# A fused gated decoder block: attention steps reordered around the router, context sums as matmuls, two chunks added by GpSimd

**Profile.** How to read it: one execution, slowest core, us unless ns; L and a number is a source line. 1 busy time by engine, 2 the same in 40 slices (tenths; PEclk the granted TensorE clock), 3 DMA queues, 4 the chain that set the end, 5 groups by cost and what they waited for, 6 DMA issues and landing times. The chain is left out here.

```text
span 735.2 us, 15212 instructions
## 1 busy us (share of the span) xinstructions
PE 616.2 (84%) x4293; PEld 502.1 (68%) x4293; DVE 453.4 (62%) x1831; ACT 333.5 (45%) x1046; POOL 318.1 (43%) x549
## 2 busy tenths in 40 slices
PE   2979988797997889787789995288798798999997
PEld 1757766675776667566577884177565687888886
DVE  3566666565576656667554331889873787575754
ACT  2646555565546556554445563255543121322221
POOL 6244446465465646545557453326663342000000
PEclk9999999999999999999999998589999899999999
DMA  8109800001000000000112211401100000000000
GB/s 254 21 5 336 290 23 9 30 6 34 1 11 26 7 29 5 27 1 13 38 45 80 74 48 53 147 28 38 36 1 1 0 1 15 2 0 14 1 15 15
DMA packets 33730, 32.71 MB, mean 44 GB/s; under 512 B 3516, under 2 KB 25437, under 8 KB 33666
## 3 DMA queue, kind: packets, MB, share of 16 engines
q1 hardware_dynamic: 26578, 24.81, 11.3%
q0 software_dynamic: 2432, 4.77, 1.8%
q10 hardware_dynamic: 4656, 2.36, 1.1%
HBM read 17.59 MB, written 14.79 MB: 44 GB/s over the span
## 5 line engine op out<-in xcount | busy, mean ns | idle before, releaser
L505 ACT ACTIVATE ARENA<-ARENA,NEGM 128x128 f32<-128x128 f32 (+1 forms) x256 | 114.1, 447 | 140.3 <-DVE NEGM L594 140.3
L653 POOL TENSOR_SCALAR ARENA<-ARENA,RCP 128x128 f32<-128x128 f32 (+1 forms) x256 | 110.6, 449 | 151.7 <-DVE RCP L616 151.7
L1334 PE MATMUL bank<-XT,SPLITS 128*128 (+1 forms) x384 | 99.8, 410 | 8.0 <-DVE ARENA L1262 8.0
L1334 PEld LDWEIGHTS bank<-XT,SPLITS 128*128 128x128 f32 x384 | 72.6, 195 | 23.3 <-DVE ARENA L1262 8.8
L1388 ACT ACTIVATE ARENA<-bank 128x512 f32<-128x512 f32 x64 | 38.2, 598 | 106.0 <-PE bank L1334 105.7
L594 DVE CUSTOM_DVE_ANT_0 ARENA<-bank,MB 128x128 f32<-128x128 f32 (+1 forms) x256 | 76.0, 351 | 15.5 <-PE bank L328 13.1
L305 PE MATMUL bank<-SPLITS 128*128 128x256 f32 x384 | 64.3, 304 | 12.7 <-DVE SPLITS L559 9.9
L305 PEld LDWEIGHTS bank<-SPLITS 128*128 128x128 f32 x384 | 50.9, 194 | 33.6 <-issue 25.2
L328 PE MATMUL bank<-ARENA 64*128 64x128 f32 (+1 forms) x512 | 60.6, 356 | 13.9 <-ACT ARENA L456 13.9
L357 PE MATMUL bank<-ARENA 128*64 128x256 f32 (+1 forms) x512 | 56.9, 343 | 13.3 <-DVE ARENA L512 13.2
L616 DVE RECIPROCAL RCP<-RSUM 128x4 f32<-128x4 f32 x64 | 11.4, 178 | 91.2 <-ACT ARENA L505 90.4
(11 more groups left out here) (280 smaller groups left out, 1210.2 us busy)
## 6 DMA issues: line engine op xcount, KB each, us to landing
slots<-WT SPq DMA_DIRECT2D x1, 8320.0 KB, 30.6
RAW<-slots SPq DMA_DIRECT2D x39, 65.0 KB, 1.9
W1RAW<-in_L_ffn_W SPq DMA_DIRECT2D x8, 256.0 KB, 2.7
CS<-in_ctx SPq DMA_DIRECT2D x8, 128.0 KB, 2.5
X<-in_x ACTq DMA_DIRECT2D x4, 256.0 KB, 11.4
ARENA<-answers SPq DMA_DIRECT2D x4, 256.0 KB, 5.2
W1RAW<-in_L_ffn_w_gate SPq DMA_DIRECT2D x8, 128.0 KB, 2.1
W1RAW<-in_L_ffn_w_up SPq DMA_DIRECT2D x8, 128.0 KB, 2.1
```

The costliest lines, as they stand in the source:

```text
L505: act.activation(SP[k][:, c:c + w], SP[k][:, c:c + w], ACT.Exp, bias=NEGM[k][:, i:i + 1], scale=-1.0, accum_out=RSUM[k][:, i:i + 1]).then_ ...
L653: last = pool.tensor_scalar(SP[k][:, c:c + w], SP[k][:, c:c + w], RCP[k][:, i:i + 1], 1.0, ALU.mult, ALU.mult)
L1334: l = pe.matmul(bank[:, :], l_[:, wc], r_[:, ds(c * W, W)], start=n == 0, stop=n == 2)
```

**Timings so far.**

| what | value |
|---|---|
| median time of three runs | 735.12 us |
| profiled execution's own time | 736.98 us |
| its span in the profile | 735.2 us |
| busy: PE, DVE, ACT, POOL | 616.2, 453.4, 333.5, 318.1 us |
| one batch of the first attention, from one 128x512 split of operands (L559) to the next, 185.10 to 228.90 us | PE 37.91, DVE 27.30, ACT 23.88, POOL 23.72 us busy |
| 455.00 to 475.30 us, answers to the first maximum of unit 0 | PE 3.77, DVE 13.88, ACT 2.05, POOL 5.81 us busy; granted TensorE clock 0.59 |
| 475.30 to 540.00 us, most of the attention units | PE 52.38, DVE 53.66, ACT 33.70, POOL 35.36 us busy |
| 600.00 to 735.00 us, the mixture | PE 127.83, DVE 86.96, ACT 34.29, POOL 8.94 us busy |

**Computes.**

```python
# reference(), cut: x and ctx are (8, 256, 128); D = 128
x = x + tanh(g_xattn[0]) * L0_xattn(layernorm(x), ctx, ctx)   # 16 heads of 64, causal, 256 x 256 scores, Wq Wk Wv Wo
x = x + tanh(g_ffn[0])   * L0_ffn(layernorm(x))               # router of 8 experts, top 2, silu(a) * g, 256 wide
x = x + tanh(g_xattn[1]) * L1_xattn(layernorm(x), ctx)        # one head of 128: causal self-attention, attention
                                                              # to ctx, then relu feed-forward of 512, layernorm each
x = x + tanh(g_ffn[1])   * L1_ffn(layernorm(x))               # router of 8 experts, top 2, silu(g) * u, 256 wide
...
def L0_ffn(x):
    logits = xf @ Wr + br
    topk_val, topk_idx = top_k(logits, 2)
    scores = softmax(topk_val)
    h = einsum('nd,edh->enh', xf, W1) + b1[:, None, :]
    a, g = split(h, 2, axis=-1)
    out_e = einsum('enh,ehd->end', silu(a) * g, W2) + b2[:, None, :]
    return sum(gathered(out_e, topk_idx) * scores)
```

**Modification.** In the first attention: the context's sum over tokens, formerly a reduction on VectorE and a broadcast, becomes two matmuls of the context with ones into the bank of the value projection, copied once by VectorE. The router's rows are turned together with the probabilities of head pair 4, in the fourth quarter of the same banks, and copied with them by VectorE, so that ScalarE's own copy goes (it stays for the last batch). The logits follow the values of head pair 4. The projection of the batch before's head pair 5 moves ahead of the first scores of a batch; the bias rows move from head pair 5 to 2 and the normalisation from 4 to 5.

Behind the routed feed-forward, chunks 2 and 3 of the answers are added by GpSimd, and their statistics and the normalisation of unit 1 follow the maximum of unit 0. Three operations on constants go ahead of the first addition, ScalarE runs one exponential on a constant ahead of the decoder, and it copies both banks of turned probabilities in the attention units instead of one.

```diff
...
@@ -127,8 +126,8 @@
         NEGM = [sb(f"NEGM{i}", [128, 4]) for i in range(2)]
         RSUM = [sb(f"RSUM{i}", [128, 4]) for i in range(2)]
         RCP = [sb(f"RCP{i}", [128, 4]) for i in range(2)]
-        PT = [ARENA[:, 3584 + 384 * i:3968 + 384 * i] for i in range(2)]
-        OT = [ARENA[:, 4352:4608], ARENA[:, 5632:5888]]
+        PT = [ARENA[:, 3584 + 512 * i:4096 + 512 * i] for i in range(2)]
+        OT = [ARENA[:, 5888:6144], ARENA[:, 5632:5888]]
         TGBO = sb("TGBO", [128, D])
         NKEEP = sb("NKEEP", [128, 2])
         FCOL = sb("FCOL", [128, 2])
...
@@ -308,6 +307,8 @@
                 at_least(pe, s("v_done"), b * (PAIRS // 2) + hp // 2)
                 if after is not None:
                     pe.wait_ge(*after)
+                if hp == 0:
+                    pe.wait_ge(s("cbar_done"), b + 1)
                 cols = ds(hp * 128, 256)
                 for q in range(QB):
                     t = ds(q * T, T)
...
@@ -336,9 +337,12 @@
                 at_least(pe, s(done), n)
                 for k, c in enumerate((h * 3 * T, h * 3 * T + T, h * 3 * T + 2 * T)):
                     last = pe.transpose(bT[h][:, k * T:(k + 1) * T], p[:, c:c + T], ident[:, :])
+                if rows is not None:
+                    pe.wait_ge(s("pay_ready"), b)
+                    last = pe.transpose(bT[h][:, 3 * T:4 * T], rows[:, h, 0, 0:D], ident[:, :])
                 last.then_inc(s(ready), 1)
-        def pe_values(pe, b, hp, routed=0, odd=0):
+        def pe_values(pe, b, hp):
             n = b * PAIRS + hp
             if hp % 2 == 0:
@@ -346,10 +350,6 @@
             pe.wait_ge(s("pta_done"), n + 1)
             pe.wait_ge(s("ptb_done"), n + 1)
             at_least(pe, s("ot_done"), n)
-            if routed and hp == 3:
-                pe_route_transposed(pe, b - 1, bO, N, PAY[1 - odd])
-            if routed and hp == 4:
-                pe.wait_ge(s("xr_done"), b)
             for k in range(QB):
                 for h in range(2):
                     v = VB[:, k, (2 * hp + h) * DH:(2 * hp + h + 1) * DH]
@@ -362,7 +362,6 @@
             at_least(pe, s("tail_done"), b)
             pe.wait_ge(s("wvo_done"), 1)
-            pe.wait_ge(s("cbar_done"), b + 1)
             pe.matmul(bA[:, N:N + D], CBARB[:, :], WVO[:, :], start=True, stop=True, skip_group_check=True)
         def pe_project(pe, b, hp):
@@ -374,13 +373,19 @@
             if hp == PAIRS - 1:
                 last.then_inc(s("acc_ready"), 1)
-        def pe_operands(pe, b):
+        def pe_operands(pe, b, routed=0):
             pe.wait_ge(s("xn_ready"), b + 1)
             pe.wait_ge(s("c_loaded"), 16 * (b + 1))
             at_least(pe, s("qk_done"), b * PAIRS)
             for k in range(QB):
                 pe.transpose(bK[:, k * T:(k + 1) * T], CS[:, k, :], ident[:, :])
+            at_least(pe, s("v_done"), b * (PAIRS // 2))
+            if routed:
+                pe.wait_ge(s("lr_done"), ONE + b - 1)
+            for k in range(QB):
+                last = pe.matmul(bV[:, 0:128], CS[:, k, :], ONES[:, :], start=k == 0, stop=k == QB - 1)
+            last.then_inc(s("cbar_ready"), 1)
             for k in range(QB):
                 last = pe.transpose(bK[:, N + k * T:N + (k + 1) * T], XN[:, k * T:(k + 1) * T], ident[:, :])
             last.then_inc(s("xct_ready"), 1)
@@ -406,11 +411,12 @@
         def pe_attention(pe, b, first, final, routed=0, odd=0):
-            pe_proj(pe, b, 0, (s("lr_done"), ONE + b - 1) if routed == 2 else None)
+            pe_proj(pe, b, 0)
             if first:
                 pe_value_weights(pe)
             if not first:
                 pe_values(pe, b - 1, PAIRS - 2)
+                pe_project(pe, b - 1, PAIRS - 3)
             for hp in range(PAIRS):
                 pe_scores(pe, b, hp)
                 if first and hp == 3:
@@ -421,32 +427,32 @@
                 if hp < PAIRS - 1:
                     pe_proj(pe, b, hp + 1, (s("rk_done"), ONE + 2 * b - 3) if routed == 2 and hp == 1 else None)
                 elif not final:
-                    pe_operands(pe, b + 1)
+                    pe_operands(pe, b + 1, routed)
                 if hp == 0 and routed == 2:
                     pe.wait_ge(s("v_done"), b * (PAIRS // 2) + 1)
                     pe_route_ranks(pe, b - 2, bV, 32)
                 if hp == 0 and final:
                     pe_counts(pe, bV, 64)
-                if hp == 6 and routed:
-                    pe.wait_ge(s("v_done"), (b + 1) * (PAIRS // 2))
-                    pe_route_logits(pe, b - 1, bV)
                 if first and hp == 0:
                     pe_uniform_weights(pe)
                 if first and hp == 2:
                     pe.wait_ge(s("cols_done"), 1)
                 if hp >= 2:
-                    pe_values(pe, b, hp - 2, routed, odd)
+                    pe_values(pe, b, hp - 2)
+                    if hp == 6 and routed:
+                        pe.wait_ge(s("v_done"), (b + 1) * (PAIRS // 2))
+                        pe_route_logits(pe, b - 1, bV, [PT[t][:, 3 * T:4 * T] for t in range(QB)])
                 elif hp == 1 and not first:
                     pe_values(pe, b - 1, PAIRS - 1)
                 if hp >= 1:
-                    pe_transpose_probs(pe, b, hp - 1)
+                    pe_transpose_probs(pe, b, hp - 1, PAY[1 - odd] if hp == 5 and routed else None)
                 elif not first:
                     pe_transpose_probs(pe, b - 1, PAIRS - 1)
                 if hp == 3:
                     pe_uniform(pe, b)
                 if hp >= 3:
                     pe_project(pe, b, hp - 3)
-                elif not first:
+                elif hp >= 1 and not first:
                     pe_project(pe, b - 1, PAIRS - 3 + hp)
         def act_qk(act, b, hp):
@@ -491,8 +497,6 @@
                     if i == 2 + hp % 2 and hp >= 2:
                         act_out(act, b, hp - 2)
-                        if hp == 5 and not first:
-                            act_route_copy(act, b - 1, bO[:, N:2 * N])
                     elif i == 3 and hp == 1 and not first:
                         act_out(act, b - 1, PAIRS - 1)
                     if i == 3 and hp % 2 == 1 and hp < PAIRS - 1:
@@ -505,11 +509,12 @@
                     act.activation(SP[k][:, c:c + w], SP[k][:, c:c + w], ACT.Exp, bias=NEGM[k][:, i:i + 1],
                                    scale=-1.0, accum_out=RSUM[k][:, i:i + 1]).then_inc(s("exp_done"), 1)
-        def dve_probs(dve, b, hp):
+        def dve_probs(dve, b, hp, rows=False):
             n = b * PAIRS + hp
             for h, ready, done in ((0, "ta_ready", "pta_done"), (1, "tb_ready", "ptb_done")):
                 dve.wait_ge(s(ready), n + 1)
-                dve.tensor_copy(PT[h][:, :], bT[h][:, 0:3 * T]).then_inc(s(done), 1)
+                w = 4 * T if rows else 3 * T
+                dve.tensor_copy(PT[h][:, 0:w], bT[h][:, 0:w]).then_inc(s(done), 1)
         def dve_bias(dve, b):
@@ -554,9 +559,9 @@
         def dve_operands(dve, b):
             dve.wait_ge(s("xchi_done"), b + 1)
-            at_least(dve, s("cbar_done"), b)
-            dve.reduce_sum(CBAR[:, :], bK[:, 0:N], AX.X).then_inc(s("cbar_sum"), 1)
             dve.tensor_tensor(XCLO[:, :], bK[:, :], XCHI[:, :].bitcast(f32), ALU.subtract).then_inc(s("xclo_done"), 1)
+            dve.wait_ge(s("cbar_ready"), b + 1)
+            dve.tensor_copy(CBARB[:, :], bV[:, 0:128]).then_inc(s("cbar_done"), 1)
         def dve_small_operands(dve, part):
@@ -603,24 +608,19 @@
                     dve.tensor_copy(NKEEP[:, :], NEGM[0][:, 0:2]).then_inc(s("neg_kept"), 1)
                 if first and hp in (0, 5, 6):
                     dve_small_operands(dve, (0, 5, 6).index(hp))
-                if hp == 1:
-                    if not first:
-                        dve_bias(dve, b - 1)
-
-                    dve.wait_ge(s("cbar_sum"), b + 1)
-                    dve.tensor_scalar(CBARB[:, :], ZERO[:, 0:128], 1.0, CBAR[:, 0:1], ALU.mult, ALU.add
-                                      ).then_inc(s("cbar_done"), 1)
+                if hp == 1 and not first:
+                    dve_bias(dve, b - 1)
                 if hp == 3:
                     dve_flags(dve, b)
                 dve.wait_ge(s("exp_done"), 4 * (n + 1))
                 dve.reciprocal(RCP[k][:, :], RSUM[k][:, :]).then_inc(s("recip_done"), 1)
                 if hp >= 1:
-                    dve_probs(dve, b, hp - 1)
+                    dve_probs(dve, b, hp - 1, hp == 5 and routed)
                 elif not first:
                     dve_probs(dve, b - 1, PAIRS - 1)
                 if hp == 3 and not first:
                     dve_stats(dve, X, (b - 1) * QB, QB, G_ATT + b - 1, (s("tail_done"), b))
-                if routed and hp == (2 if final else 5):
+                if routed and hp == 2:
                     dve_bias_rows(dve, b - 1)
                 if final and hp == 5:
                     dve_bias_rows(dve, b)
@@ -636,7 +636,7 @@
```

(71 more changed lines are left out.)

**Forecast.** VectorE was taken to bound the answers and units; in the first attention VectorE and ScalarE alternate, with TensorE nearly full. 735.1 - 4 (answers) - 5.5 (units), attention nothing, gave about 726 us, range 719.5 to 731.

**Outcome.** Slower: a run takes 2.0% more time than it did.

The changed kernel takes 750.41 us (median of 4 runs, 749.32 to 752.9); the kernel before takes 735.95 us on the same occasion. The ratio is 1.0195, with a 95% interval of 1.0159 to 1.0231. The profiled execution took 752.9 us, its span is 750.8 us (before: 735.2).

The account below looks back on a forecast made before the run.

Parts of the forecast that it names:

- only change places on VectorE: First attention: moving the bias rows and the normalisation within VectorE's program was taken to cost nothing.
- The forecast of nothing, plus or minus 4 us: First attention, seven batches: ScalarE copy and sum saved, against wider copies, two more matmuls and the 0.61 us projection.
- The answers, forecast 4 us: Behind the routed feed-forward: GpSimd adds chunks 2 and 3, their statistics move later; 4 us gained by unit 1's first maximum.
- way to no gain: Projection and wider copies cost 0.9 us per batch, first root waits 2.6 us, ScalarE limits the units: near 736 us.
- The units, forecast 5.5 us: Eight attention units: VectorE's copy goes to ScalarE, gaining 1.0 us in each of four units, 0.5 us in three.
- ScalarE becoming the limit: Attention units: ScalarE, given VectorE's copy, becomes the limit; part of the feared outcome near 736 us.

**Why the prediction was wrong.**

The prediction was 726 us, 9.5 us less than before: 4 us by moving two chunks of additions from VectorE to GpSimd, 5.5 us in the attention units of the decoder by moving a copy from VectorE to ScalarE, and nothing, plus or minus 4 us, in the first attention.

**Main cause.** The kernel became 14.5 us slower (750.4 against 736.0 us), and nearly all of it is one wait of 12.85 us, once, in batch 1 of the first attention. The bias rows were moved from head pair 5 to head pair 2 on VectorE, and there they wait for four loads of at most 2 KB queued behind an 8.3 MB fill that takes 30 us. With that move alone made in the kernel before, it took 751.2 us, with a wait of 13.3 us in the trace. With these loads issued ahead of the fill, the changed kernel took 736.7 us, 0.22% above the kernel before (0.04% to 0.40%). Both agree with the difference in batch 1, 54.97 against 41.21 us.

**The step that failed.** The prediction said that the bias rows and the normalisation "only change places on VectorE" and counted the attention as nothing, plus or minus 4 us. It added up busy times and did not ask when the operand lands. The trace of the kernel before showed it: the fill is issued at 59.38 us and lands 30.6 us later, at 89.98 us; the first of the bias loads is issued behind it at 62.81 us, and their user starts at 90.48 us, hardly behind the landing of the fill. Head pair 3's maxima started at 74.68 us there; whatever stands ahead of them and needs that load comes 13 to 15 us too early. That a wait is absent from a trace did not mean that there was room.

**The place mattered in a second way too.** With the bias rows put back and the normalisation left in its new place, at head pair 5 as well, the kernel took 754.0 us: the wait was gone, but behind the bias rows the normalisation met GpSimd's scatter and subtraction and took 2.39 us for two instead of 0.80, in each later batch. With both put back it took 740.9 us. In the changed kernel as it was measured this collision is absent (0.78 to 0.80 us), so it is no part of the 14.5 us.

**The rest of the attention.** The forecast of nothing, plus or minus 4 us, held only at its edge without the wait. With the bias loads issued ahead of the fill the changed kernel took 736.7 us, with the answers and units changed alone and the attention of before 732.6 us, so the remaining reorderings of the attention cost about 4 us. That the first of the two comes out near the kernel before is a loss of 4 us and a gain of 2.8 us that nearly cancel. From the split of a batch's operands (VectorE's 128x512 subtraction) to its first maximum the changed kernel took 5.04 us in batch 1 instead of 4.28, where a projection of 0.71 us now stands ahead; with those loads ahead of the fill this stretch grew by 4.1 us in sum over batches 1 to 7 (35.7 against 31.6 us). That is of the size of the loss, but no run moved the projection alone, and batches 1 to 6 as a whole grew by 2.1 us only; how the 4 us divide was not tried.

**The answers, forecast 4 us.** The prediction took 4 us as gained by the first maximum of unit 1, by letting GpSimd add two chunks and moving their statistics behind the first maximum of unit 0. The direction was right, the size was not: 1.15 us (26.76 us behind the last store of an answer, before 27.91). It let unit 0 start up to 7.5 us earlier, with its scores ready when they were before; it started 2.3 us earlier. Three things made the scores late: VectorE's second addition took 1.63 us instead of 0.69, the four normalisations took 3.14 us instead of 1.11, both while GpSimd adds, and between them VectorE waited 2.16 us instead of 0.21 for the reciprocal root, which GpSimd took behind its additions. The prediction had this wait, at 2.6 us, but only in its way to no gain. With VectorE adding all chunks itself, two of them behind the first maximum, unit 0 started 7.0 us earlier than in the kernel before, the gain by the first maximum of unit 1 was 2.9 us, and the kernel took 729.5 instead of 732.6 us. So the gain up to there needs no GpSimd, and GpSimd's additions took much of it back. The SBUF page of the Trainium skill (SBUF — State Buffer, section "SBUF: two separate sides") says that VectorE and GpSimd share a pair of ports as an exclusive lock: of a GpSimd operation and one of VectorE that runs in a mode with both ports, or has two SBUF inputs while GpSimd reads SBUF too, the one that starts first holds the pair for the whole instruction, and the other one blocks. The durations here agree: the addition of 1.63 us began 0.35 us into a GpSimd addition of 1.43 us and ended 0.55 us behind it, and the run without GpSimd's additions restores 0.69 us. No run here tests the ports by themselves.

**The units, forecast 5.5 us.** The prediction took 1.0 us for each wide unit (attention to the context) and 0.5 us for each narrow one. Measured from unit 1's to unit 7's first maximum: 41.91 us before, 39.85 after, 2.1 us. In a wide unit ScalarE did take the copy of 0.69 us and the wait ahead of it off VectorE. But the four normalisations behind it started earlier, met two 128x512 operations of GpSimd instead of one, and took 3.27 us instead of 2.47. The trace before already had them at 2.47 us there, against 1.11 us where GpSimd was idle. ScalarE becoming the limit, which the prediction feared, was not what happened: from unit 0's first maximum to 541 us ScalarE was busy for 31.61 of 50.70 us, VectorE for 47.02.

**Open.** From unit 7's first maximum to the end the profile of the changed kernel is 1.5 us longer, that of the changed kernel with the bias load ahead of the fill 0.3 us shorter (212.0 against 212.3 us); what makes the 1.5 us was not settled.

**What to carry to other kernels.**

Before an operation is moved forward in one engine's program, look up when its operand lands, with everything queued ahead of its load, and not only which engine has time. A small load with an early user belongs ahead of a large one that nobody needs yet. A move of work between VectorE and GpSimd, or of VectorE work in time, should be costed with the durations that the trace shows beside a busy GpSimd (here 2.4 to 3.3 us for four normalisations beside 128x512 operations of GpSimd, instead of 1.1), and with what waits behind GpSimd (here the reciprocal root, 2.16 us). A single long wait in one pass of a loop shows in the 40 slices of the page and by comparing the starts of one operation per pass in both traces, before any engine's total is looked at.

**What the hardware showed that was not expected.**

Four small loads, 5 KB together, were kept by a fill of 8.3 MB: issued behind it, they were there only at 88.22 us, 30 us after the fill was issued (58.35 us); issued ahead of it, they had landed when their user came at 75.11 us.

Work taken off VectorE came back as longer instructions: where GpSimd's work came to run beside VectorE's normalisations, they took about three times as long (0.80 us for two became 2.39, 1.11 us for four became 3.14), and GpSimd's first two additions took 1.43 and 1.59 us against 1.25 and 1.26 us for the next two. Adding on VectorE alone was no slower (729.5 against 732.6 us in the medians).
